# A top-k threshold search on split integer keys, a last stage moved into the experts' block, and an earlier output of the last expert's first rows

## The edit

The scores' bits are split into a top part (bits 16 and up) and a low part (16 bits). Seven rounds search the top part, as integers against float candidates; then one operation forms a key from both parts, and eight rounds search that. The next three candidates are formed in one operation from the count of hits and a base that is made while TensorE counts; the rounds are written out, without a loop, on VectorE and TensorE. The last stage no longer has a block of its own: each engine goes on to it behind the experts, and the loads wait for the scatters' semaphore. The first batch is loaded in four pieces, all loads are issued without waiting for each other, the statistics have five groups (one, one, two, two and two batches) with tiles of their own, and the last batch is added and stored in two halves. The last expert's first two row blocks are multiplied out and copied after its sixth hidden block, ahead of the seventh and eighth. `Norm` now takes the number of its columns, and the old `close` is removed.

```diff
+HALF = 16
+TOP = (BITS - HALF) // 2
+UNITS = [4 ** (ROUNDS - 1 - i) for i in range(ROUNDS)]
...
+class CloseProgram:
+    pass
+def close_layer(nc, s, out, ctx, summed):
+    x = s.x
+    sb = lambda n, shape: ctx.enter_context(nc.sbuf_tensor("cl_" + n, shape, F32))
+    sem = lambda n: ctx.enter_context(nc.semaphore("cl_" + n))
+    y = sb("y", [P, B * TT * D])
+    groups = [(0,), (1,), (2, 3), (4, 5), (6, 7)]
+    norms = [Norm(sb, f"_{n}", TT * len(g)) for n, g in enumerate(groups)]
+    place = {b: (n, i * TT) for n, g in enumerate(groups) for i, b in enumerate(g)}
+    first_in, y_in = [sem(f"first_in{t}") for t in range(TT)], [sem(f"y_in{b}") for b in range(1, B)]
+    fill, x_out, var_ready, rstd_ready, shift_ready, normed, x_ready = (
+        sem(n) for n in ("fill", "x_out", "var_ready", "rstd_ready", "shift_ready", "normed", "x_ready"))
+    acc_rows = s.acc_dram.rearrange("(g p) c -> p g c", p=P)
+    out_rows = out.rearrange("b (t p) c -> p (b t) c", p=P)
+    tiles = lambda v, b, t0, t1: v[:, (b * TT + t0) * D:(b * TT + t1) * D]
+    p = CloseProgram()
+    PARTS = [(b, 0, TT) for b in range(B - 1)] + [(B - 1, 0, TT // 2), (B - 1, TT // 2, TT)]
+    def sync(sp):
+        summed(sp)
+        for t in range(TT):
+            sp.dma_start(tiles(y, 0, t, t + 1), acc_rows[:, t, :]).then_inc(first_in[t], 16)
+        for b in range(1, B):
+            sp.dma_start(batch_of(y, b).rearrange("p (t c) -> p t c", t=TT), acc_rows[:, TT * b:TT * b + TT, :])\
+                .then_inc(y_in[b - 1], 16)
+        for n, (b, t0, t1) in enumerate(PARTS):
+            sp.wait_ge(x_ready, n + 1)
+            sp.dma_start(out_rows[:, TT * b + t0:TT * b + t1, :],
+                         tiles(y, b, t0, t1).rearrange("p (t c) -> p t c", c=D)).then_inc(x_out, 16)
+        sp.wait_ge(x_out, 16 * len(PARTS))
+    def scalar(act):
+        for n, g in enumerate(groups):
+            act.wait_ge(shift_ready, n + 1)
+            for b in g:
+                for t in range(TT):
+                    norms[n].scaled(nc, tile_of(y, b, t), tile_of(y, b, t), place[b][1] + t).then_inc(normed, 1)
+    def gpsimd(pool):
+        for norm in norms:
+            pool.memset(norm.mhalf[:, :], -0.5).then_inc(fill, 1)
+        pool.wait_ge(fill, len(groups))
+        for n, g in enumerate(groups):
+            pool.wait_ge(var_ready, n + 1)
+            norms[n].root_shift(pool, rstd_ready, n + 1, shift_ready, TT * len(g))
+    def vector(dve):
+        steps = s.steps.on(dve)
+        def rows(n):
+            for b in groups[n]:
+                for t in range(TT):
+                    if b == 0:
+                        dve.wait_ge(first_in[t], 16)
+                    elif t == 0:
+                        dve.wait_ge(y_in[b - 1], 16)
+                    norms[n].tile_stats(nc, steps, tile_of(y, b, t), place[b][1] + t)
+        def whole(n):
+            norms[n].whole_stats(nc, steps, var_ready, minus=True, n=TT * len(groups[n]))
+        def add(b, t0=0, t1=TT):
+            dve.wait_ge(normed, TT * b + t1)
+            nc.vector.tensor_tensor(tiles(y, b, t0, t1), tiles(y, b, t0, t1), tiles(x, b, t0, t1), ALU.add)\
+                .then_inc(x_ready, 1)
+        dve.wait_ge(fill, len(groups))
+        for n in range(3):
+            rows(n)
+            whole(n)
+        rows(3)
+        add(0)
+        whole(3)
+        rows(4)
+        add(1)
+        whole(4)
+        for b in range(2, B - 1):
+            add(b)
+        for b, t0, t1 in PARTS[B - 1:]:
+            add(b, t0, t1)
+    p.sync, p.scalar, p.gpsimd, p.vector = sync, scalar, gpsimd, vector
+    return p
...
-        unit = sb("unit", [P, ROUNDS])
-        next_cand = sb("next_cand", [P, ROUNDS * 3], I32)
+        unit, ladder = sb("unit", [P, ROUNDS, 3]), sb("ladder", [P, ROUNDS, 3])
         cols = sb("cols", [P, 2 * P])
-        met = sb("met", [P, 3, 2 * P], BF16)
+        key = h[:, 0, 0:2 * P]
+        top_part, low_part = gate[:, 0, 0:2 * P].bitcast(I32), gate[:, 1, 0:2 * P].bitcast(I32)
         part, hit, hits = sb("part", [P, 3], BF16), sb("hit", [P, 3]), sb("hits", [P, 1])
-        inc, low, cand = sb("inc", [P, 1], I32), sb("low", [P, 1], I32), sb("cand", [P, 3], I32)
+        low = sb("low", [P, 2], I32)
...
+        space.close()
+        last_stage = close_layer(nc, s, out, ctx, lambda eng: eng.wait_ge(added, 16 * BLK * NE))
...
-            def move_o(e, half):
-                if half == 0:
+            def move_o(e, half, steps=(0, 1)):
+                if half == 0 and 0 in steps:
                     act.wait_ge(added, ADDS * e)
-                for n in range(2 * half, 2 * half + 2):
+                for n in (2 * half + step for step in steps):
...
+                    if last and q == HC + 2:
+                        move_o(e, 0, (0,))
...
-                move_o(e, 0)
+                move_o(e, 0, (1,) if last else (0, 1))
...
-            steps.did(nc.vector.memset(low[:, :], 0))
-            steps.did(nc.vector.memset(inc[:, :], 0))
             for j in range(3):
-                steps.did(nc.vector.memset(cand[:, j:j + 1], (j + 1) << (BITS - 2)))
+                steps.did(nc.vector.memset(value[:, 0, j:j + 1], float((j + 1) << (BITS - 2))))
+                steps.did(nc.vector.memset(value[:, 1, j:j + 1], float((j + 1) << (HALF - 2))))
             dve.wait_ge(exp_ready, 1)
             steps.did(nc.vector.tensor_reduce(esum[:, :, 0], score[:, :, :], AX.X, ALU.add))
             steps.settle()
...
             steps.did(nc.vector.tensor_copy(cols[:, :], bank[0][:, 0:2 * P]))
             steps.settle()
+            bits = cols[:, :].bitcast(I32)
+            steps.did(nc.vector.tensor_scalar(top_part, bits, HALF, HALF, ALU.logical_shift_right,
+                                              ALU.logical_shift_left))
+            steps.did(nc.vector.tensor_scalar(low_part, bits, (1 << HALF) - 1, None, ALU.bitwise_and))
+            steps.settle()
             def search(i):
+                phase, end = int(i >= TOP), i in (TOP - 1, ROUNDS - 1)
+                keys, against = (top_part, key)[phase], value[:, phase, :]
                 for j in range(3):
-                    nc.vector.tensor_scalar(met[:, j, :], cols[:, :], cand[:, j:j + 1].bitcast(F32), None, ALU.is_ge, ALU.add,
+                    nc.vector.tensor_scalar(met[:, j, :], keys, against[:, j:j + 1], None, ALU.is_ge, ALU.add,
                                             accum_out=part[:, j:j + 1]).then_inc(part_ready, 1)
-                steps.did(nc.vector.tensor_tensor(low[:, :], low[:, :], inc[:, :], ALU.bitwise_or))
+                rungs = ladder[:, phase * TOP:phase * TOP + 1, 0:1] if end else ladder[:, i + 1:i + 2, :]
+                n = 1 if end else 3
+                steps.did(nc.vector.tensor_scalar(base[:, 0:n], rungs.rearrange("p r j -> p (r j)"), value[:, phase, 0:1],
+                                                  None, ALU.add))
                 dve.wait_ge(count_done, i + 1)
                 steps.did(nc.vector.tensor_scalar(hit[:, :], bank[3][:, 0:3], float(CAP), None, ALU.is_ge, ALU.add,
                                                   accum_out=hits[:, :]))
                 steps.settle()
-                steps.did(nc.vector.tensor_tensor(inc[:, :], hits[:, :], unit[:, bass.ds(i, 1)], ALU.mult))
+                if end:
+                    outs = (low[:, phase:phase + 1], found[:, phase:phase + 1])
+                else:
+                    outs = (value[:, phase, :],)
+                for to in outs:
+                    steps.did(nc.vector.scalar_tensor_tensor(out=to, in0=unit[:, i, 0:n], scalar=hits[:, :],
+                                                             in1=base[:, 0:n], op0=ALU.mult, op1=ALU.add))
                 steps.settle()
-                steps.did(nc.vector.scalar_tensor_tensor(out=cand[:, :], in0=next_cand[:, bass.ds(3 * i, 3)],
-                                                         scalar=low[:, :], in1=inc[:, :].to_broadcast([P, 3]),
-                                                         op0=ALU.bitwise_or, op1=ALU.bitwise_or))
-                steps.settle()
-            UNROLL = 3
-            steps.loop(0, ROUNDS // UNROLL, lambda i: [search(UNROLL * i + k) for k in range(UNROLL)], 4 * UNROLL)
-            steps.did(nc.vector.tensor_tensor(low[:, :], low[:, :], inc[:, :], ALU.bitwise_or))
+            for i in range(TOP):
+                search(i)
+            steps.did(nc.vector.scalar_tensor_tensor(out=key, in0=top_part, scalar=found[:, 0:1],
+                                                     in1=low_part, op0=ALU.subtract, op1=ALU.add))
             steps.settle()
-            nc.vector.tensor_copy(low_wide[:, :], low[:, :].bitcast(F32).to_broadcast([P, P])).then_inc(aside_ready, 1)
+            for i in range(TOP, ROUNDS):
+                search(i)
+            steps.did(nc.vector.tensor_tensor(low[:, 0:1], low[:, 0:1], low[:, 1:2], ALU.bitwise_or))
+            steps.settle()
```

(86 more changed lines are left out.)

## What the kernel has to compute

```python
scores = jax.nn.softmax(xt @ wg, axis=-1)                  # 4096 tokens, 8 experts
top_scores, sel = jax.lax.top_k(scores.T, CAPACITY)        # 1024 tokens for each expert
token_idx = sel.reshape(-1)
routed = xt[token_idx] * top_scores.reshape(-1, 1)
routed = routed.reshape(NUM_EXPERTS, CAPACITY, dim)
h = jax.nn.silu(jnp.einsum('ecd,edh->ech', routed, w1)) * jnp.einsum('ecd,edh->ech', routed, w3)
routed_out = jnp.einsum('ech,ehd->ecd', h, w2).reshape(-1, dim)
out = jnp.zeros_like(xt).at[token_idx].add(routed_out)
...
x = x + _layernorm(_L1_ffn_ref(_layernorm(x, axis=-1), ...), axis=-1)
```

## Baseline

| what | value |
|---|---|
| median of three runs | 1162.22 us (1160.56 to 1163.17) |
| profiled execution: its time, its span | 1160.92 us, 1159.1 us |
| busy share of the span: PE, DVE, ACT, POOL | 82%, 72%, 46%, 41% |
| search: one compare (L1885), x45 | 476 ns |
| search: candidates (L1894), x15; inc (L1892), x15 | 222 ns; 159 ns |
| search: copy of 128 x 256 ahead of it (L1878) | 0.42 us |
| scatter to acc_dram: from issue to landing | 3.8 us |
| last expert's copies out of PSUM (L1809) start at | 1094.02, 1096.84, 1099.72, 1102.60 us |
| last stage: first load, from issue to landing | 3.98 us |
| last stage: four statistics on DVE, one batch | 1.41 us |
| last stage: from ln_dif to the end of ln_var, one batch | 1122.62 to 1123.62 us |
| last stage: root, then shift on POOL | 1.01 to 1.92 us, 0.20 to 1.06 us |
| last stage: four scalings on ACT, one batch | 2.07 us |
| last stage: one addition on DVE; one store, to landing | 1.22 us; 3.1 us |

### Its profile

The page is one execution under the profiler, slowest core; times in us unless marked ns, Lnnn a source line. Parts: engine busy times, 40 slices in busy tenths (PEclk is TensorE's granted clock), DMA queues, the critical chain, the costliest instruction groups (busy, mean ns, idle before and its releaser), DMA issues. The chain is left out here.

```text
span 1159.1 us, 23326 instructions
## 1 busy us (share of the span) xinstructions
PE 954.1 (82%) x8707; PEld 767.3 (66%) x8739; DVE 830.1 (72%) x2082; ACT 534.4 (46%) x974; POOL 480.5 (41%) x404
## 2 busy tenths in 40 slices
PE   5999999998799889999999983501899999999900
PEld 4766667676577668777787762301788888889800
DVE  5688888888988788888898755377665665645326
ACT  4344333334467455566566654700444444444314
POOL 1112222212434264656656533102266667755234
PEclk9999999999999989999999995755899999999955
DMA  7500000000000000000000002401245544553155
GB/s 278 191 1 0 0 0 0 0 1 1 1 0 0 1 2 3 2 3 0 0 0 0 1 2 66 150 0 52 79 115 115 105 100 81 118 116 47 23 130 188
DMA packets 47903, 56.99 MB, mean 49 GB/s; under 512 B 11492, under 2 KB 39653, under 8 KB 47717
## 3 DMA queue, kind: packets, MB, share of 16 engines
q1 hardware_dynamic: 33970, 37.98, 9.9%
q0 software_dynamic: 12288, 17.05, 8.7%
q10 hardware_dynamic: 1586, 1.19, 0.3%
HBM read 39.29 MB, written 21.10 MB: 52 GB/s over the span
## 5 line engine op out<-in xcount | busy, mean ns | idle before, releaser
L148 POOL TENSOR_TENSOR ln_rstd<-ln_var,ln_mhalf 128x4 f32<-128x4 f32 x64 | 69.9, 1092 | 295.6 <-DVE ln_var L142 278.8
L1735 POOL DMA_INDIRECT acc_dram<-moe_o,moe_mine x64 | 107.6, 1681 | 111.3 <-ACT moe_o L1809 94.2
L1997 DVE TENSOR_TENSOR moe_h<-bank,moe_gate 128x512 f32<-128x512 f32 x64 | 44.2, 691 | 100.5 <-PE bank L87 100.5
L1726 POOL DMA_INDIRECT moe_got<-z_dram,moe_mine x64 | 70.9, 1108 | 87.4 <-DVE moe_mine L1962 68.2
L1108 POOL TENSOR_TENSOR hh_feat<-hh_ex,hh_rtot 128x1024 f32<-128x1024 f32 x32 | 61.9, 1935 | 107.6 <-DVE hh_rtot L1328 107.6
L85 PE MATMUL bank<-moe_rh,moe_wl 128*128 128x512 f32 x256 | 102.2, 399 | 1.5 <-issue 1.5
L86 PE MATMUL bank<-moe_rl,moe_wh 128*128 128x512 f32 x256 | 100.8, 394 | 0.0
L87 PE MATMUL bank<-moe_rh,moe_wh 128*128 128x512 f32 x256 | 100.7, 393 | 0.0
L1819 ACT ACTIVATE moe_gate<-bank 128x512 f32<-128x512 f32 x64 | 38.3, 598 | 85.6 <-PE bank L87 85.6
L85 PE MATMUL bank<-moe_wh,moe_hl 128*128 128x256 f32 x256 | 72.9, 285 | 0.0
L87 PE MATMUL bank<-moe_wh,moe_hh 128*128 128x256 f32 x256 | 72.4, 283 | 0.0
(11 more groups left out here) (289 smaller groups left out, 2969.4 us busy)
## 6 DMA issues: line engine op xcount, KB each, us to landing
moe_raw<-in_w SPq DMA_DIRECT2D x24, 512.0 KB, 4.9
x<-in_x SPq DMA_DIRECT2D x8, 512.0 KB, 12.1
acc_dram<-const_zeros SPq DMA_DIRECT2D x8, 512.0 KB, 7.9
z_dram<-moe_o SPq DMA_DIRECT2D x8, 512.0 KB, 3.1
cl_y<-acc_dram SPq DMA_DIRECT2D x8, 512.0 KB, 4.6
out<-cl_y SPq DMA_DIRECT2D x8, 512.0 KB, 3.1
moe_got<-z_dram,moe_mine POOLq DMA_INDIRECT x64, 2.8
acc_dram<-moe_o,moe_mine POOLq DMA_INDIRECT x64, 3.8
```

The lines of the kernel that those rows point to most:

```text
L148: pool.tensor_tensor(self.rstd[:, :], self.var[:, :], self.mhalf[:, :], ALU.pow).then_inc(rstd_ready, 1)
L1726: pool.indirect_dma_start(got[:, e % 2, j, :], None, s.z_dram, rows_of(e, j))\
L1735: pool.indirect_dma_start(s.acc_dram, rows_of(e, j), o[:, j, :], None, compute_op=ALU.add)\
L1997: nc.vector.tensor_tensor(h[:, q % 2, :], bank[4 + q % 2][:, :], gate[:, q % 2, :], ALU.mult)\
```

## Expected

The prediction named three stretches: the serial threshold search on VectorE, the scatters with the change of block, and the last stage's chain. Gains of 6, 5.5 and 8 us sum to 19.5 us, giving 1143 us; range 1136 to 1150.

## On the chip

Faster: a run takes 1.6% less time than it did.

| | before | after |
|---|---|---|
| median of four runs, us | 1161.39 (1159.96 to 1163.17) | 1143.34 (1141.73 to 1143.97) |
| span of the profiled execution, us | 1159.1 | 1140.9 |

The ratio is 0.9842, with a 95% interval of 0.9823 to 0.986: 18.0 us faster. The forecast was 1143.0 us, in a range of 1136 to 1150.

What follows compares the result with a forecast made beforehand.

Steps and rivals of the forecast that it cites:

- The search: Threshold search, a serial chain on VectorE with every other engine waiting: 6 us gained, all on the path.
- the dropped step: Search rounds: dropping the inc step, 0.31 us from inc to cand in each of 15 rounds, gains 4.7 us.
- the turns of the loop: Search loop: four turns dropped, each 0.43 us before the next compare, gain 1.7 us.
- addresses known ahead: Search rounds: addresses and waits known ahead may give 0.1 us more in each round, 1.5 us.
- new operations: Search: two 256-wide operations ahead, one between the parts and two small ones cost about 1.6 us.
- integer keys compare as fast as floats: Search compares on VectorE: assumed equally fast with integer keys, within the 6 us gain.
- The change of block: Between the last scatter's landing, about 1112.2, and the last stage's first load at 1117.18: 5.0 us.
- The output order: Last expert's scatters: two blocks put out early let GpSimd start the other six about 1098.2, ending 0.9 us sooner.
- The last stage: Final stage, first load to end: 31 us instead of 41.9 by the chain; 8 us counted, as stores may queue.
- a chain: Last stage: VectorE 18.5 us, GpSimd 2.2, ScalarE 4.1, addition 0.6, store 3, first tile 2.5: 31 us.
- stores that may queue: End of the last stage: stores come bunched and may queue, so 8 us of gain is counted.

## Looking back

### Why the prediction was right in its sum and wrong in some of its terms

**The main cause.** Three stretches that no other work covered each became shorter: the search from 39.16 to 32.52 us (6.64), the gap from the last scatter to the first load of the last stage from 8.83 to 3.71 us (5.12), and the last stage from 41.92 to 34.47 us (7.45). Undone one at a time, they grew again in the traces: the old search put back took 39.16 us, the gap with the last stage in a block of its own was 8.84 us, and the last stage with its additions among the statistics took 39.35 us. The medians of these three kernels, 1147.69, 1146.63 and 1148.75 us, lie above the 1143.34 us of the changed one, but their spread is too wide to give the shares. The earlier output of the last expert's first rows gave 1.36 us more. That is 20.6 us. Two stretches that the change hardly touches, and that the prediction left out, were longer by 1.59 and 0.78 us in the trace after; they spread as much among kernels whose code there is the same. What is left is the 18.2 us between the two spans and, by the medians, 18.0 us.

**The search: 6 us predicted, 6.6 measured, with its parts mis-sized.** The prediction counted 4.7 us for the dropped step (15 times 0.31), 1.7 us for the turns of the loop and 1.5 us for addresses known ahead, less 1.6 us for new operations; that makes 6.3. With the old search written out without loops, and its steps and keys as they were, the stretch took 34.12 us: writing out gave 5.04 us, not 3.2, and the split keys with one step fewer gave 1.60 us net, not 3.1. The term that failed is the price of a step. Inside the loop, the operation that forms the increment started 0.30 us behind the count of hits, and the candidates 0.31 us behind the increment; both read an operand whose address comes from the loop's counter. Written out, the gaps are 0.21 and 0.19 us. The compare behind the candidates, whose addresses are constant in both, starts 0.26 us behind them in both. So about a third of what the step seemed to cost went with the loop's addresses, and a step dropped from written-out code is worth 0.20 us a round, 3.0 us in 15 and not 4.7. Known addresses gave 0.2 us a round, about 3 us, where the prediction put 0.1 us that no row gave. One error was too high and the other too low, so that the total came out close was luck. That integer keys compare as fast as floats was right: compares start 0.40 us apart with either.

**Written-out code showed no delay of its own.** The rounds follow each other every 2.03 or 2.04 us. Only the first, 2.10 us, and the seventh, 2.68 us with the forming of the key behind it, are longer.

**The change of block: 5.0 us predicted, 5.12 measured.** With the new last stage put back in a block of its own, the last scatter and the first load lay 8.84 us apart again, as in the kernel before. Of that, 3.7 us stay without the block: the scatter's landing.

**The output order: 0.9 us predicted, 1.36 in the traces.** GpSimd still scatters a block every 1.86 us, and six are left behind the last expert's second copy, as forecast. The first of them starts 0.87 us after that copy starts, where 1.34 us had been assumed from the first copy. This part was not undone by itself, but all seven traces that have it show 4.39 or 4.40 us from the last copy to the last scatter, where the kernel before shows 5.75. The prediction also put this and the block at 5.5 us together, though its own two terms make 5.9.

**The last stage: 8 us predicted, 7.45 measured, by another limit.** The prediction added up a chain: VectorE until the last statistics, then root, scaling, addition and store, 31 us, and 3 us on top for stores that may queue, a guess that no row gave. VectorE was to be through with its statistics 21 us after the first load; it was after 22.22 us, and from there to the end it was 12.25 us where the chain had 9.9. In the trace after, the root and shift of the last group took 3.4 us (1128.82 to 1132.21) and not 2.2, and VectorE waited 1.78 us for the second batch. But the chain is not what ended the stage. These windows of the trace after show the stores (us; busy time and instructions of PE, PEld, DVE, ACT, POOL; granted clock, DMA share, GB/s):

```profile
1131.00:1135.00 4.00, 0.00 (x0) 0.00 (x0) 2.94 (x4) 2.76 (x6) 1.12 (x2) 0.50 1.00 338
1135.00:1140.00 5.00, 0.00 (x0) 0.00 (x0) 1.87 (x3) 1.28 (x3) 0.00 (x0) 0.50 0.99 343
```

The DMA engines are full from 1131 to 1140 us, 0.9 us ahead of the end. Three kernels ended 12.25, 12.29 and 12.27 us after VectorE started the additions that stand behind all the statistics. These were the changed kernel, one with the statistics in groups of one batch, and one with at most two loads under way. VectorE needed 8.36 us for those additions in the first and 6.96 us in the second, which changed nothing at the end. Six batches of 512 KB at 340 GB/s are 9.3 us of it. So the remark that stores come bunched was the term that counted, and the stage now depends on when VectorE is through with its statistics; that the 3 us put down for it came so close was luck. Whether the engines or the memory hold the stores to this rate no run separates. The Trainium skill, in "DMA: Bandwidth & Descriptors", section Specifications, gives about 358 GB/s as the limit of the memory (HBM) for one core; the stores' 338 to 343 GB/s lie just below it, but the loads of the same stage moved 361 GB/s from 1112 to 1116 us, so by this trace it is no hard limit.

**What shortened the last stage.** With the additions put back among the statistics, in groups of one batch, it took 39.35 us; with groups of one batch but the statistics first, 36.89 us; with the last six batches in groups of two, 34.47 us. So the order gave 2.5 us and grouping 2.4 us (three sets of small operations fewer on VectorE); as the stage of the changed kernel took 33.41 to 34.61 us in four traces, grouping may be worth 2.3 to 3.5 us. The remaining 2.6 us, from 41.92 to 39.35, go with the two ends: the first statistics started 2.1 us after the first load where it had been 4.0, as the first batch comes in four pieces, and the last addition started 3.3 us ahead of the end where it had been 4.6, as the last batch is stored in halves. That makes 3.2 us, of which 0.6 us went again: from the first statistics to the first addition it was 6.61 us, with waits for loads, where it had been 5.99. These two were read from traces and not undone singly. With at most two loads under way the stage took 35.26 us, 0.7 to 1.9 us more than in those four traces, and the median of the kernel was 1143.43 us, against 1143.34.

### What to carry to other kernels

Price a step in a serial loop by a written-out round, not by the distance between starts inside the loop: here the same dependent step cost 0.31 us with an address from the loop's counter and 0.19 us with a constant one. Where the last stage of a kernel stores more than the DMA engines carry in the time that is left, count back from the end by the bytes of the stores; what sets the time is when the first of the bunch can leave. A stage that only has to wait for a semaphore need not have a block of its own: the change of block cost 5.1 us here.

### What the runs showed of the hardware that was not expected

A root on GpSimd takes longer if it starts while VectorE adds two tensors in SBUF. From GpSimd's timeline of the kernel with groups of one batch, the last two roots:

```profile
1128.74 1.01 POOL L149 TENSOR_TENSOR cl_ln_rstd<-cl_ln_var,cl_ln_mhalf 128x4 f32<-128x4 f32 x1 [1.05 <-DVE cl_ln_var L143]
...
1132.09 1.91 POOL L149 TENSOR_TENSOR cl_ln_rstd<-cl_ln_var,cl_ln_mhalf 128x4 f32<-128x4 f32 x1 [2.06 <-DVE cl_ln_var L143]
```

The same 128 x 4 root takes 1.01 us beside statistics and 1.91 us beside additions (VectorE's run of additions starts at 1131.91); with eight columns it was 1.64 and 2.54 us in the changed kernel. The Trainium skill, in "GPSIMD Engine Reference", section 1, Specifications, says that the two engines share their SBUF interfaces and contend where a VectorE instruction has two inputs in SBUF; the traces agree, with 0.90 us for each of these roots. They also show that the price is what is left of the addition under way. In the kernel before, a root that started 0.18 us behind an addition (1130.82, 1130.64) took 0.90 us longer, and a shift 0.22 us behind one (1135.37, 1135.15) took 1.06 us instead of 0.20; with additions among the statistics, a shift 0.57 us behind one (1115.15, 1114.58) took 0.70 us. Each ended 1.07 or 1.08 us plus its own time behind the start of that addition. A root already under way when that last addition started took its usual 1.01 us (1114.07).

TensorE's granted clock came up earlier in the first expert after the change and then fell again. Windows of the kernel before, then of the one after (us, PE busy, granted clock, DMA share, GB/s):

```profile
816.00:820.00 4.00, 4.00 (x15) 0.75 0.38 108
820.00:824.00 4.00, 2.17 (x14) 1.00 0.25 68
824.00:828.00 4.00, 4.00 (x19) 1.00 0.00 0
```

```profile
811.00:815.00 4.00, 4.00 (x17) 0.98 0.41 115
815.00:819.00 4.00, 2.13 (x12) 0.87 0.24 68
819.00:823.00 4.00, 4.00 (x14) 0.70 0.00 0
```

In both TensorE waits in the middle window for the second half of the gathered rows, 1.83 us before and 1.88 us after. Before, the clock stays at its upper level (2.4 GHz) behind that wait; after, it falls to the lower one (1.2 GHz) for a part of the next windows. From the copy of the threshold to the last expert's last copy the eight traces make two groups, 315.56 to 316.00 us (three, the kernel before among them) and 316.78 to 316.95 us (five, the changed one among them), and kernels with the new search are in both. In all five of the longer group the clock falls so: in the 4 us window that holds most of the fall it is 0.66 to 0.73. In the three of the shorter group it stays at 1.00 behind the wait; the old search in loops is in the longer group, the same search written out in the shorter. So this 0.8 us goes with the clock and not with the search; what decides whether the clock falls was not followed further.
